# An LSTM step with c as a fourth element of its scan, f's term as a product of two tensors, and i's products ahead of o's

## The edit

The scan of c gets a fourth element for each value: c_now is the third addend (it lies in `addend` itself), tf * c_now the fourth, so the 1.0 is no longer added in f's term. ScalarE writes c_now, behind the tanh of c. The tanh of c lies in o's bank. DVE copies i's seeds between h and h_lo, and o's seeds behind h_lo. TensorE makes the early pair of products for i, not for o. The products of `high(G)` move 4 columns in place of 28, all products with copies 28 in place of 24.

```diff
-LOW_COPIES, HIGH_COPIES = 12, 7
+COPIES = 14
-        fac, cs = (beside(I, HC * 3, BESIDE + 32 * j).rearrange("p (c j) -> p c j", j=3) for j in (0, 1))
-        tc = beside(I, HC, BESIDE + 64)
+        fac, cs = (beside(I, HC * 4, BESIDE + 32 * j).rearrange("p (c j) -> p c j", j=4) for j in (0, 1))
+        tc = beside(O, HC)
-        addend = sb("addend", [P, HC, 3])
-        c_now = sb("c_now", [P, HC])
+        addend = sb("addend", [P, HC, 4])
+        c_now = addend[:, :, 2]
 # ScalarE
-                activation(tc, cs[:, :, 2], ACT.Tanh, scale=0.5).then_inc(s_tanh, 1)
+                activation(tc, cs[:, :, 3], ACT.Tanh, scale=0.5).then_inc(s_tanh, 1)
+                activation(c_now, cs[:, :, 3], ACT.Identity, scale=0.5).then_inc(s_tanh, 1)
 # VectorE
-                v.scalar_tensor_tensor(addend[:, :, 2], tf, 1.0, c_now[:], ALU.add, ALU.mult).then_inc(s_scan, 1)
+                v.tensor_tensor(addend[:, :, 3], tf, c_now, ALU.mult).then_inc(s_scan, 1)
...
                 v.tensor_scalar(to1[:], to[:], 1.0, LO, ALU.add, ALU.mult).then_inc(s_own, 1)
-                v.tensor_copy(parts[O], seeds[:, piece % 2, at, O * HC:I * HC, :].rearrange("p c j -> p (c j)"))
...
-                v.tensor_scalar(c_now[:], cs[:, :, 2], 0.5, None, ALU.mult)
+
+                dve.wait_ge(s_tanh, TANHS * n + C_NOW_OF)
+                v.tensor_copy(parts[I], seeds[:, piece % 2, at, I * HC:GATES, :].rearrange("p c j -> p (c j)")).then_inc(s_seeded, 1)
 
                 dve.wait_ge(s_own, 2 * n + 2)
                 v.scalar_tensor_tensor(h_lo, h_hi, -LO, by_batch(h_now), ALU.mult, ALU.add).then_inc(s_hlo, 1)
-
-                v.tensor_copy(parts[I], seeds[:, piece % 2, at, I * HC:GATES, :].rearrange("p c j -> p (c j)")).then_inc(s_seeded, 1)
+                v.tensor_copy(parts[O], seeds[:, piece % 2, at, O * HC:I * HC, :].rearrange("p c j -> p (c j)")).then_inc(s_oseed, 1)
 # TensorE
                 low(F)
                 low(G)
-                one_column(O, blocks[:EARLY // 2])
+                pe.wait_ge(s_seeded, n)
+                one_column(I, blocks[:EARLY // 2])
 
                 pe.wait_ge(s_hlo, n + 1)
                 high(F, 1).then_inc(s_mul, 1)
-                high(G, HIGH_COPIES).then_inc(s_mul, 1)
-                pe.wait_ge(s_seeded, n)
-                one_column(I, blocks)
+                high(G, 1).then_inc(s_mul, 1)
+                one_column(I, blocks[EARLY // 2:])
                 and_low(I, 1).then_inc(s_mulio, 1)
-                one_column(O, blocks[EARLY // 2:])
+                pe.wait_ge(s_oseed, n)
+                one_column(O, blocks)
                 and_low(O, 1).then_inc(s_mulio, 1)
```

More of the change, by code:

```diff
@@ L43 @@
 I_OF, O_OF = 1, 2
-TF_OF, TO_OF, TC_OF = 1, 2, 3
+TF_OF, TO_OF, TC_OF, C_NOW_OF = 1, 2, 3, 4
+TANHS = 4
 LOGITS = 1
@@ L223, in cond_resid_kernel @@
         s_hhi, s_hlo = sem("h_hi_ready"), sem("h_lo_ready")
-        s_mul, s_mulio, s_sum, s_tanh = sem("f_g_multiplied"), sem("i_o_multiplied"), sem("f_g_c_summed"), sem("f_o_c_tanh")
+        s_mul, s_mulio, s_sum, s_tanh = sem("f_g_multiplied"), sem("i_o_multiplied"), sem("f_g_c_summed"), sem("f_o_c_tanh_and_c_now")
         s_scan, s_seeded = sem("scan_operands_ready"), sem("i_seeds_in_place")
+        s_oseed = sem("o_seeds_in_place")
         s_piece, s_staged, s_added = sem("piece_of_steps_done"), sem("piece_staged"), sem("h_added_to_x")
@@ L490, in _ @@
             link(v.memset(ones[:], 1.0))
-            link(v.memset(c_now[:], 0.0))
+            link(v.memset(addend[:], 0.0))
             link(v.memset(half_lo, 0.5 / LO))
@@ L669, in lstm @@
                 summed(g_sum, G).then_inc(s_sum, 1)
-                dve.wait_ge(s_tanh, 3 * n + TF_OF)
-                v.scalar_tensor_tensor(addend[:, :, 2], tf, 1.0, c_now[:], ALU.add, ALU.mult).then_inc(s_scan, 1)
+                dve.wait_ge(s_tanh, TANHS * n + TF_OF)
+                v.tensor_tensor(addend[:, :, 3], tf, c_now, ALU.mult).then_inc(s_scan, 1)
                 dve.wait_ge(s_scan, 3 * n + 3)
@@ L690, in lstm @@
                     router(ROUTER_OP[(s, IN_STEP)], tile, ch)
-                dve.wait_ge(s_tanh, 3 * n + TO_OF)
+                dve.wait_ge(s_tanh, TANHS * n + TO_OF)
                 v.tensor_scalar(to1[:], to[:], 1.0, LO, ALU.add, ALU.mult).then_inc(s_own, 1)
-                v.tensor_copy(parts[O], seeds[:, piece % 2, at, O * HC:I * HC, :].rearrange("p c j -> p (c j)"))
-                dve.wait_ge(s_tanh, 3 * n + TC_OF)
+                dve.wait_ge(s_tanh, TANHS * n + TC_OF)
                 if not final:
@@ L855, in low @@
             def low(q):
-                n = LOW_COPIES
+                n = COPIES
                 for m in range(KC):
@@ L877, in one_column @@
                     for part, half in ((wh_lo[:, c, w], 1), (wh_hi[:, c, w], 1)):
-                        mm(copies(q, m, LOW_COPIES)[:, :, :, 1], part, hh[:, c, half:half + 1, :].broadcast_to([P, LOW_COPIES, B]),
+                        mm(copies(q, m, COPIES)[:, :, :, 1], part, hh[:, c, half:half + 1, :].broadcast_to([P, COPIES, B]),
                            start=False, stop=False, skip_group_check=True)
```

## The computation

```python
xW = jnp.einsum('ntd,dk->tnk', x, Wx) + b
def step(carry, xw_t):
    prev_h, prev_c = carry
    a = xw_t + prev_h @ Wh
    i = jax.nn.sigmoid(a[:, :Hdim])
    f = jax.nn.sigmoid(a[:, Hdim:2 * Hdim])
    o = jax.nn.sigmoid(a[:, 2 * Hdim:3 * Hdim])
    g = jnp.tanh(a[:, 3 * Hdim:])
    next_c = f * prev_c + i * g
    next_h = o * jnp.tanh(next_c)
    return ((next_h, next_c), next_h)
# x (2, 1024, 256): 1024 steps one after the other, batch 2, H = 256
x = x + lstm(x)
# then x + a mixture of two shared and eight routed experts (top 2) on x
```

## Where the time went without the edit

| what | value |
|---|---|
| time, median of 3 runs | 1883.15 us |
| the profiled execution: its span | 1881.0 us |
| busy: PE, DVE, ACT | 1807.7, 1543.4, 855.9 us |
| chain that ended last, by engine | DVE 44%, PE 41%, ACT 10%, issue 5% |
| granted TensorE clock | 9 tenths or more in all 40 slices |
| tanh of f in two successive steps starts at | 1000.23 and 1002.02 us |
| in a later step: tanh of f, tanh of g, f's term start at | 1014.53, 1014.64, 1014.72 us |

### Its profile

The page is one execution under the profiler, slowest core; times in us unless marked ns, Lnnn a source line. Parts: engine busy times, 40 slices in busy tenths (PEclk is TensorE's granted clock), DMA queues, the critical chain, the costliest instruction groups (busy, mean ns, idle before and its releaser), DMA issues.

```text
span 1881.0 us, 111282 instructions
## 1 busy us (share of the span) xinstructions
PE 1807.7 (96%) x45655; PEld 1605.0 (85%) x45655; DVE 1543.4 (82%) x13319; ACT 855.9 (46%) x5545; POOL 121.8 (6%) x404
## 2 busy tenths in 40 slices
PE   9999999999999999999999999999999999999999
PEld 8888888888888888888888888888888888888888
DVE  7888888888888888888888888888888888888885
ACT  4564444444444444444444444444444444444442
POOL 0000000000000000000000000000000000000000
PEclk9999999999999999999999999999999999999999
DMA  3300000000000000000000000000000000000000
GB/s 134 97 26 4 4 7 4 7 4 4 6 4 7 4 4 7 4 6 4 7 4 4 7 4 7 4 4 7 4 7 4 4 7 4 7 4 7 4 4 7
DMA packets 8448, 20.85 MB, mean 11 GB/s; under 512 B 1280, under 2 KB 5760, under 8 KB 7552
## 3 DMA queue, kind: packets, MB, share of 16 engines
q1 hardware_dynamic: 7504, 13.60, 2.2%
q10 hardware_dynamic: 432, 0.13, 0.0%
HBM read 11.63 MB, written 2.10 MB: 7 GB/s over the span
## 4 chain that ended last, share of the span: by engine, by line
DVE 44%; PE 41%; ACT 10%; issue 5%; DVEq 0%; PEldq 0%
PE gates L860 16%; DVE gates L676 8%; DVE gates L660 8%; ACT gates L371 7%; PE gates L878 7%; DVE to L692 7%; PE gates L867 6%; DVE addend L672 5%; DVE hh L697 4%; DVE gates L693 3%; DVE gates L688 3%; PE acc_lg L904 2%; PE up_rt L898 2%; PE gates L886 2%; DVE hid_rt L645 2%
## 5 line engine op out<-in xcount | busy, mean ns | idle before, releaser
L878 PE MATMUL gates<-hh,wh_lo 128*128 128x24 f16 x8184 | 783.1, 183 | 0.0
L878 PE MATMUL gates<-hh,wh_hi 128*128 128x24 f16 x8184 | 783.1, 183 | 0.0
L878 PEld LDWEIGHTS gates<-hh,wh_hi 128*128 128x128 f16 x8184 | 549.4, 96 | 0.0
L878 PEld LDWEIGHTS gates<-hh,wh_lo 128*128 128x128 f16 x8184 | 548.3, 95 | 0.0
L371 ACT ACTIVATE gates<-gates 128x4 f32<-128x4 f32 x1024 | 161.8, 158 | 825.2 <-DVE gates L660 824.8
L860 PEld LDWEIGHTS gates<-hh,wh_lo 128*128 128x128 f16 x8184 | 271.6, 96 | 266.6 <-DVE hh L697 264.7
L886 PE MATMUL gates<-hh,wh_small 128*128 128x2 f16 x8184 | 489.0, 164 | 0.0
L860 PE MATMUL gates<-hh,wh_lo 128*128 128x24 f16 x8184 | 380.3, 184 | 68.7 <-DVE hh L697 14.0
L660 DVE TENSOR_TENSOR_SCAN gates<-part_fac,gates 128x8 f32<-128x8 f32 x2048 | 295.6, 179 | 157.8 <-PE gates L867 132.4
L867 PE MATMUL gates<-hh,wh_hi 128*128 128x4 f16 x8184 | 370.3, 171 | 0.0
L886 PEld LDWEIGHTS gates<-hh,wh_small 128*128 128x128 f16 x8184 | 349.4, 96 | 0.0
(11 more groups left out here) (231 smaller groups left out, 2592.4 us busy)
## 6 DMA issues: line engine op xcount, KB each, us to landing
sw_sb<-sw SPq DMA_DIRECT2D x6, 512.0 KB, 4.0
rw_sb<-rw SPq DMA_DIRECT2D x2, 1024.0 KB, 5.7
rw_sb<-rw SPq DMA_DIRECT2D x4, 512.0 KB, 3.7
x_sb<-xT SPq DMA_DIRECT2D x1, 1920.0 KB, 9.5
outT<-osb SPq DMA_DIRECT2D x15, 128.0 KB, 2.2
wh_sb<-wh SPq DMA_DIRECT2D x2, 512.0 KB, 4.3
wx_sb<-wx SPq DMA_DIRECT2D x1, 1024.0 KB, 6.8
x_sb<-xT SPq DMA_DIRECT2D x1, 128.0 KB, 4.6
```

The lines of the kernel that those rows point to most:

```text
L878: mm(copies(q, m, LOW_COPIES)[:, :, :, 1], part, hh[:, c, half:half + 1, :].broadcast_to([P, LOW_COPIES, B]), start=False, stop=False, ski ...
```

## A guess before measuring

The prediction took a loop of waits over 1,023 dependent steps as the bound. It summed -13 + 10 - 5 = -8 ns a step, about -6 us with some steps giving less: 1877 us, range 1868 to 1887.

## On the chip

Slower: a run takes 0.67% more time than it did.

| | before | changed |
|---|---|---|
| median, us | 1883.17 (4 runs) | 1896.2 (4 runs, 1895.52 to 1896.28) |
| ratio to before, 95% interval | | 1.0067 (1.0054 to 1.0079) |
| span of the profiled execution, us | 1881.0 | 1893.4 |

A forecast was written before the change was run, and what follows sets the result against it.

The forecast's parts named there:

- about 13 ns less: f's term ahead of the c scan: as a plain product it takes 151 ns where the fused one takes 164.
- The longer scan, 8 to 11 ns: The c scan has 16 elements for 12, forecast to take 8 to 11 ns more, all on the loop.
- The small gain of 5 ns before h_hi: Between c's tanh and h_hi: the copy of o's seeds leaves that place, forecast to save 5 ns a step.
- i's tanh comes earlier: Before the c scan: i's last product stands two matmuls further ahead, g's writes fewer columns; needed for the 13 ns to show.
- The strongest way to the slower side: i's tanh stays behind g's on ScalarE; the scan's 11 ns are paid each step: 1894 us; slower by over 0.2%: 0.18.
- c's copy on ScalarE and the moved seed copies cost nothing: Between h and h_lo: forecast to cost nothing, since h_lo still waits for the product h before it.
- Matmuls with 28 columns for 24: TensorE's products with copies: forecast to issue as before, since 28-column ones did not stand further apart.
- the loop of waits bounds the kernel: Where the change acts, a loop of waits repeated for 1,023 dependent steps sets the time, not any engine's total.
- steps bound by the mixture's work give less: Some of the steps were held to gain less than the forecast -8 ns, giving about -6 us in total.

## Looking back

### Why the prediction was wrong

**The main cause: the c scan got four more elements a step, and nothing on the loop got shorter.** With 16 elements in place of 12 the scan takes 199 ns for 190, and each of the 1,023 steps waits for it. The kernel before with this longer scan alone was 10.4 us slower (ratio 1.0050, 1.0033 to 1.0066); the changed kernel with the old scan and the old form of f's term was not slower at all (ratio 0.9992, 0.9983 to 1.0002). The whole change cost 13.0 us in the first comparison and 9.7 us in a later one. Two more kernels both had the new schedule, one with the longer scan and one with the old scan and its f's term, and took 1896.67 and 1885.65 us. Their mean steps differ by 10.6 ns: 8.4 between the start of the scan and the tanh of c, and 1.8 at f's term, whose output goes to every fourth element for the longer scan and to every third for the old one.

**The step that failed: "about 13 ns less" from f's term (f's share of the old c) as a plain product in place of a fused add and multiply.** It measured 2 ns more, 166 for 164. The prediction took the price from another plain product of the same size, h, which the trace showed with 151 ns and which stands straight behind h_hi, a fused one. That difference was not one of form. At f's term's own place the plain and the fused form took 166 ns both. And when h and h_hi changed places, the plain product went to 158 ns from 151 to 153, and the fused one from 158 to 151: whichever comes straight behind another instruction shows 5 to 7 ns less. Two more pieces are small: with the SBUF operand first the term took 163 ns for 166; with its output every fourth element in place of every third it took 166 for 164, also in the kernel before with the longer scan alone, which kept the fused form and the separate c. This accounts for most of the 15 ns between 151 and 166, and leaves about 3 ns that no run here names.

The Trainium skill ("VectorE: DVE Perf Modes", The TRN2 errata) gives (N+151)/0.96 ns for an fp32 `tensor_tensor` add, measured there at N of 512 and 2048; carried to N = 4 that is an estimate of 161 ns. The product of four elements was seen here with 151, 158, 163 and 166 ns, by place and operands, from 10 ns below that estimate to 5 above it.

**The longer scan, 8 to 11 ns: right.** It measured 8.3 ns in the duration and 7.7 ns from the start of the scan to the tanh of c.

The slope is 8.3 / 4, about 2.1 ns for an element; from 8 to 12 elements it was 11 to 12 ns, but between scans with different operands. Plain two-tensor instructions in the trace of the kernel before, a product of 256 elements and a sum of 128:

```profile
L645 DVE TENSOR_TENSOR hid_rt<-ge,up_sh 128x256 f32<-128x256 f32 x120 | 49.2, 410 | 0.0
...
L656 DVE TENSOR_TENSOR osb<-acc_lg,xt 128x128 f32<-128x128 f32 x30 | 8.4, 280 | 0.0
```

The difference is 130 ns for 128 elements, about 1.0 ns an element. The Trainium skill ("Vector Engine (DVE) Microarchitecture Reference", Measured stream behaviour on trn2, Rate slope and fixed cost) states 1.0417 ns a column for built-in operations of one and two sources. The trace agrees for these two, while the element of a scan measured about twice that.

**The small gain of 5 ns before h_hi: nothing.** The copy of o's seeds stood before h_hi, the instruction that makes the high part of h, and the prediction held it for a delay. With that copy gone h_hi starts 190.8 ns behind the start of c's tanh, and 190.6 before. The gap of 0.04 us that the prediction read was two rounded times subtracted. By the records the tanh of c starts 613.3 ns behind the tanh of f, lasts 158.0, and h_hi starts at 803.9: a gap of 32.6 ns, as at the other hand-overs (32 to 35 ns).

**Right, but worth nothing: i's tanh comes earlier.** It starts 13 ns and g's 10 ns earlier after the tanh of f. But f's term and i's tanh had ended within 1 ns of each other before, and f's term did not come earlier, so the scan did not either. The lead of i's tanh, now 12 ns at their ends, would have counted only if f's term had become shorter; the prediction had seen this condition and got it. The strongest way to the slower side that the prediction named, i's tanh no earlier and the longer scan paid in full, had the right form (the scan starts when it did, its extra length is paid in each step, 1894 us) but the wrong reason: not ScalarE's i held the scan back, f's term did.

**Right: c's copy on ScalarE and the moved seed copies cost nothing.** From h to h_lo (the low part of h, which the `high` products of the next step wait for) it is 185.6 ns in both kernels, and the kernel with the new schedule alone took the time of the kernel before. Matmuls with 28 columns for 24 were forecast to issue as before; those of i and o started 25.7 ns apart and not 25.0. That cost at most about 1 ns on the loop (722.6 to 723.4 ns from h_lo to the next tanh of f).

**Right: the loop of waits bounds the kernel.** The mean step grew by 12.1 ns, and 1,023 times that is the growth of the span. But "steps bound by the mixture's work give less" was not right: 1,012 of 1,023 steps before lasted within 5 ns of the same 1,787 ns, so the mixture bounds almost none of them.

**Open:** the kernel before took 1883.2 us in one comparison and 1886.5 and 1886.8 us in the others, while the changed one took 1896.2 and 1896.5 us. So the medians put the cost of the change between 10 and 13 us. No trace of the kernel before was taken in the later comparisons that would tell which link was longer there. Links of unchanged code do differ by a nanosecond or two between executions: the tanh of f took 158.0 ns in both first traces and 159.9 in that of the new schedule alone. So a difference of that size between two traces alone is not shown to come from the edit. That of f's term, 166 ns with its output in every fourth element and 164 in every third, stands in five traces against two; the 3 ns of the swapped operands stand in one.

### What to carry to other kernels

In this loop of dependent tiny instructions, turning work into more elements of a scan cost about 2 ns an element on the loop, while a simpler form of an instruction of four elements gave nothing back. Take the price of an instruction from its own row or from one at the same kind of place (first behind a wait, or straight behind another), and read differences of ten nanoseconds from mean distances over all steps and not from one line of the timeline. Shorten the operand that arrives last; before adding a wait to an instruction that already has one, count what it costs.

### What the runs showed of the hardware that was not expected

- The recorded duration of a VectorE instruction of four elements went with its place: 158 ns first behind a wait and 151 to 153 ns straight behind another, for a plain product and for a fused one alike.
- Two waits before one VectorE instruction made its start about 70 ns later than one wait does: 104 ns after the later of the two events in place of 33 to 35 ns, at two places of one kernel. In that kernel, with h also standing ahead of h_hi, the step grew by 195 ns in the mean ((2093.4 - 1894.4) us / 1023). At a place straight behind a running instruction the difference was smaller: in every eighth step of the changed kernel the copy of i's seeds has two waits in place of one, and it starts 82 ns behind h's start in place of 68.
- A scan of 16 elements takes 8.3 ns more than one of 12, about 2.1 ns an element, where plain two-tensor instructions of 128 and 256 elements differ by about 1.0 ns an element.
